# A four-layer graph network: DMA issues of x moved from ScalarE to GpSimd, and four fewer whole pieces in the sets of the last three stages

## The diff under test

The issue of the moves of `x` from GCN1 on, and of the stores from GCN2 on, goes from ScalarE to GpSimd, which has a loop of its own for it. A GpSimd loop waits until both of a panel's transfers have landed (`out_x`) before it passes on the two semaphores (`x_moved`, `x_stored`) that other engines wait for. Piece 5 leaves the whole sets of GCN2 and HYPER, pieces 6 and 8 that of NORMED, each for panels 1 to 3; these 12 pieces are split instead.

```diff
-WHOLE = {..., GCN2: (4, 5, 8, 11), HYPER: (4, 5, 8, 11), NORMED: (6, 7, 8)}
+WHOLE = {..., GCN2: (4, 8, 11), HYPER: (4, 8, 11), NORMED: (7,)}
 BORDER = {
...
-    GCN2: {... "act": {..., 9: (12, 13)},
+    GCN2: {... "act": {..., 9: (12,)},
-    HYPER: {... "act": {..., 8: (9, 10, 11)},
+    HYPER: {... "act": {..., 8: (9, 10)},
...
@@ gpsimd
+            out_x = flag("out_x")
+            def store_x(s, p, dst):
+                pool.wait_ge(flag(f"y_up{s}"), KT * (p + 1))
+                pool.dma_start(dst[place(s, p)], t2[:, :]).then_inc(out_x, 16)
+            def move_x(s, block, src):
+                pool.dma_start(xf[BUF[s]][:, block * KT:(block + 1) * KT, :], rows(src[:, :])).then_inc(out_x, 16)
+            for p in range(PANELS):
+                pool.wait_ge(flag("gcn1_x"), p + 1)
+                move_x(GCN2, place(GCN1, p), t2)
+                pool.wait_ge(out_x, 16 * (p + 1))
+                pool.sem_inc(x_moved[GCN2], 16)
+            for p in range(PANELS):
+                store_x(GCN2, p, x_dram[HYPER])
+                pool.wait_ge(flag("gcn2_g"), p + 1)
+                pool.wait_ge(flag(f"new_x{GCN2}"), p + 1)
+                move_x(HYPER, place(GCN2, p), t1)
+                pool.wait_ge(out_x, 16 * (PANELS + 2 * (p + 1)))
+                pool.sem_inc(x_moved[HYPER], 16)
+                pool.sem_inc(x_stored[GCN2], 16)
+            for p in range(PANELS):
+                store_x(HYPER, p, x_dram[NORMED])
+                pool.wait_ge(flag(f"new_x{HYPER}"), p + 1)
+                move_x(NORMED, place(HYPER, p), t0)
+                pool.wait_ge(out_x, 16 * (3 * PANELS + 2 * (p + 1)))
+                pool.sem_inc(x_moved[NORMED], 16)
+                pool.sem_inc(x_stored[HYPER], 16)
+            for p in range(PANELS):
+                store_x(NORMED, p, out)
+                pool.wait_ge(out_x, 16 * (5 * PANELS + p + 1))
+                pool.sem_inc(x_stored[NORMED], 16)
@@ scalar, finish
 # GCN1, step 9
-                        act.wait_ge(flag("gcn1_x"), p + 1)
-                        move_x(GCN2, place(s, p), t2)
 # GCN2, step 6
-                        store_x(s, p)
 # GCN2, step 13
-                    if q == 13:
-                        act.wait_ge(flag("gcn2_g"), p + 1)
-                        act.wait_ge(flag(f"new_x{s}"), p + 1)
-                        move_x(HYPER, place(s, p), t1)
 # HYPER, step 11
-                    if q == 11:
-                        store_x(s, p)
-                        act.wait_ge(flag(f"new_x{s}"), p + 1)
-                        move_x(NORMED, place(s, p), t0)
 # NORMED, step 9
-                    if q == 9:
-                        store_x(s, p)
```

More of the change, by code:

```diff
@@ L83 @@
 GROUP = 32
-WHOLE = {KNN: tuple(range(9)), GCN1: (), GCN2: (4, 5, 8, 11), HYPER: (4, 5, 8, 11), NORMED: (6, 7, 8)}
+WHOLE = {KNN: tuple(range(9)), GCN1: (), GCN2: (4, 8, 11), HYPER: (4, 8, 11), NORMED: (7,)}
 WHOLE_SECOND = (0, 1, 5, 6, 7, 8, 9, 10, 11)
@@ L93 @@
     KNN: {"pe": {4: (4,), 5: (6,)}, "act": {0: (0,), 5: (5,), 7: (9, 10)}, "dve": {0: (0, 1, 2, 3), 6: (8,), 7: (9, 10)}},
-    GCN2: {"pe": {1: (2,), 5: (6,), 6: (8,)}, "act": {0: (0, 1, 5), 6: (6, 7, 8), 7: (9,), 8: (10, 11), 9: (12, 13)},
+    GCN2: {"pe": {1: (2,), 5: (6,), 6: (8,)}, "act": {0: (0, 1, 5), 6: (6, 7, 8), 7: (9,), 8: (10, 11), 9: (12,)},
            "dve": {0: (4, 5), 6: (6, 7), 7: (9, 10), 8: (11,), 9: (12, 13)}},
-    HYPER: {"pe": {1: (2,), 5: (6,)}, "act": {0: (0, 1, 4, 5, 6), 6: (7,), 7: (8,), 8: (9, 10, 11)},
+    HYPER: {"pe": {1: (2,), 5: (6,)}, "act": {0: (0, 1, 4, 5, 6), 6: (7,), 7: (8,), 8: (9, 10)},
             "dve": {0: (4, 5, 6), 6: (7,), 7: (8,), 8: (9, 10, 11)}},
@@ L531, in store_x @@
                 act.wait_ge(flag(f"y_up{s}"), KT * (p + 1))
-                dst = out if s == NORMED else x_dram[{KNN: GCN2, GCN2: HYPER, HYPER: NORMED}[s]]
-                act.dma_start(dst[bass.ds(place(s, p), 1)].rearrange("o p n -> (o p) n"), t2[:, :]).then_inc(x_stored[s], 16)
+                act.dma_start(x_dram[GCN2][bass.ds(place(s, p), 1)].rearrange("o p n -> (o p) n"), t2[:, :])\
+                   .then_inc(x_stored[s], 16)
             def move_x(s, block, src):
```

## What the kernel has to compute

```python
def lap_mul(A, x):  d = 1 / sqrt(A.sum(-1));  return d[:, None] * (A @ (d[:, None] * x))
# layer 0: smooth x, keep the 4 nearest rows of each row, then lap_mul(S + adj, x) @ W2 + b2
x = layernorm(x + layer0(x, adj))
# layer 1: two graph convolutions
h = relu(adj @ (x @ W1) + b1);  x = layernorm(x + relu(adj @ (h @ W2) + b2))
# layer 2: hyperbolic mean: tanh, artanh and norms of every row around one product with adj
XW = mobius_matvec(W, x);  gamma = 2 / max(1 - sum(XW * XW), 1e-5)
x = layernorm(x + expmap0(relu(logmap0(mean_of(adj @ (gamma * XW), adj @ (gamma - 1))))))
# layer 3: r * ((adj + I) @ (r * (x @ W))), with r = rsqrt(adj.sum(1) + 1e-6)
x = layernorm(x + layer3(x, adj))
```

## Where the time went without the edit

| what | value |
|---|---|
| median of 3 runs | 1606.69 us |
| profiled execution, its span | 1606.02 us, 1604.2 us |
| PE, DVE, ACT, POOL busy over the span | 92%, 76%, 46%, 18% |
| one panel of HYPER (L1343 at 1291.64 to L1343 at 1343.73 in the chain) | 52.1 us |
| one panel of NORMED (L1238 at 1460.36 to L1238 at 1509.62 in the chain) | 49.3 us |
| PE waits from 1070 to 1604 us, all releasers | 6.4 us |
| DVE, ACT busy in 1245 to 1290 us (HYPER) | 39.84, 30.55 of 45 us |
| the chain's last VectorE group (L802) | 1599.61 to 1601.15 us |

### One profiled run, no edit

One profiled execution on the slowest core, in us unless ns is written; L12 is line 12 of the kernel. 1 busy time (PEld: TensorE's weight loads), 2 busy tenths in 40 slices (PEclk: granted clock), 3 DMA queues, 4 the chain that ended last, 5 costly groups with the idle time before them and its releaser, 6 DMA issues.

```text
span 1604.2 us, 17649 instructions
## 1 busy us (share of the span) xinstructions
PE 1481.4 (92%) x5928; PEld 1028.8 (64%) x5928; DVE 1211.2 (76%) x1520; ACT 740.1 (46%) x564; POOL 293.3 (18%) x326
## 2 busy tenths in 40 slices
PE   0658999989999998999999999999999999999996
PEld 0324456756666655555768888877777677767775
DVE  6888747848999985554977786787867888787776
ACT  0000026636656652221447665666646657354443
POOL 0000000016656627777600000000000000000000
PEclk9979999999999999999999999999999999999999
DMA  9997787748898889899789996999979898699992
GB/s 381 421 414 284 282 281 274 290 195 325 335 357 332 360 325 368 326 376 381 264 333 366 373 369 260 391 356 353 373 278 366 333 347 352 255 365 356 347 370 89
DMA packets 84566, 529.60 MB, mean 330 GB/s; under 512 B 12513, under 2 KB 17633, under 8 KB 29857
## 3 DMA queue, kind: packets, MB, share of 16 engines
q1 hardware_dynamic: 61488, 480.28, 76.8%
q10 hardware_dynamic: 14960, 36.18, 6.0%
q0 software_dynamic: 8064, 12.47, 2.6%
HBM read 440.80 MB, written 75.50 MB: 322 GB/s over the span
## 4 chain that ended last, share of the span: by engine, by line
PE 47%; DVE 8%; issue 4%; ACT 2%; POOL 1%; DMA 1%; DVEq 0%; ACTq 0%
PE ps L1247 22%; PE ps L1253 11%; PE ps L1238 10%; DVE low L775 3%; PE ps L1200 2%; ACT high L512 2%; POOL gathered L485 1%; PE ps L1219 1%; DVE t L802 1%; DMA xh<-t 1%; DVE stats L788 1%; PE ps L1205 0%; DVE t L923 0%; PE ps L1194 0%; PE ps L1343 0%
## 5 line engine op out<-in xcount | busy, mean ns | idle before, releaser
L775 DVE TENSOR_TENSOR low<-raw,high 128x2048 fp32r<-128x2048 f32 x225 | 505.7, 2289 | 141.7 <-ACT high L512 139.1
L512 ACT ACTIVATE high<-raw 128x2048 fp32r<-128x2048 f32 x225 | 422.7, 1909 | 131.9 <-PE ps L1253 61.2
L1247 PE MATMUL ps<-high,xh 128*128 128x512 f32 x964 | 309.8, 403 | 4.6 <-ACT high L512 3.7
L1247 PE MATMUL ps<-high,xl 128*128 128x512 f32 x964 | 297.7, 390 | 0.0
L1238 PE MATMUL ps<-raw,xh 128*128 128x512 f32 x632 | 278.6, 595 | 1.1 <-ACT scores L717 1.1
L1253 PE MATMUL ps<-low,xh 128*128 128x512 f32 x964 | 260.4, 392 | 15.3 <-DVE low L775 15.3
L1253 PEld LDWEIGHTS ps<-low,xh 128*128 128x128 f32 x964 | 180.6, 188 | 57.5 <-DVE low L775 20.6
L1247 PEld LDWEIGHTS ps<-high,xh 128*128 128x128 f32 x964 | 179.1, 188 | 54.0 <-issue 13.2
L1238 PEld LDWEIGHTS ps<-raw,xh 128*128 128x128 f32 x632 | 120.1, 191 | 138.2 <-issue 134.6
L1247 PEld LDWEIGHTS ps<-high,xl 128*128 128x128 f32 x964 | 181.0, 188 | 38.2
L717 ACT ACTIVATE scores<-ps 128x1024 f32<-128x1024 f32 x128 | 128.8, 1025 | 84.1 <-PE ps L1424 68.4
(11 more groups left out here) (192 smaller groups left out, 1266.2 us busy)
## 6 DMA issues: line engine op xcount, KB each, us to landing
raw<-at SPq DMA_DIRECT2D x388, 1024.0 KB, 6.2
score_rows<-scores SPq DMA_DIRECT2D x31, 2048.0 KB, 6.6
xh<-t ACTq DMA_DIRECT2D x24, 512.0 KB, 8.2
raw_held<-at SPq DMA_DIRECT2D x8, 1024.0 KB, 13.1
xr<-x_in ACTq DMA_DIRECT2D x12, 512.0 KB, 8.5
x_after<-t ACTq DMA_DIRECT2D x12, 512.0 KB, 6.8
xr<-x_after ACTq DMA_DIRECT2D x12, 512.0 KB, 6.8
scaled_rows<-t ACTq DMA_DIRECT2D x4, 512.0 KB, 7.9
```

Source lines behind the costliest of these rows:

```text
L512: act.activation(high[:, q % HI], raw[:, slot_of(s, q)], ACT.Copy).then_inc(hi_ready, 1)
L775: TT(low[:, slot], raw[:, slot], high[:, q % HI].bitcast(F32), ALU.subtract).then_inc(lo_ready, 1)
L1247: mm(acc(p, i * BANK, BANK), x_part[:, at_tile + j, :], chunk(high[:, q % HI, j], i), start=(q, j) == (0, 0) and x_part is xh[b], stop=False)
```

## Expected

TensorE was taken to bound GCN2 and NORMED, VectorE and ScalarE HYPER's chain. Terms -3.5 - 1.5 + 4.8 + 0.5 = +0.3 us gave about 1607 us, rounded towards the time before: 1606 us, range 1599 to 1613.

## On the chip

The kernel now needs 0.8% more time.

| | before | after |
|---|---|---|
| median of 4 runs | 1606.63 us | 1620.04 us (1614.52 to 1622.0) |
| ratio | | 1.008, 95% interval 1.0063 to 1.0098 |
| profiled execution, its span | 1606.02 us, 1604.2 us | 1614.52 us, 1612.4 us |

The change makes the kernel slower, by about 13 us. The profiled execution of the change is the shortest of its four. The first marks to compare are the starts of GCN2's first transposes: 1034.0 us after, 1037.6 us before. Those 3.6 us come from KNN or ahead of it, where nothing is changed: GpSimd's first gather starts at 592.8 instead of 596.6 us. The same mark lies at 1037.4 to 1041.9 us in the traces of all six experiments. So this profile shows less of the loss than the median does, and the stages are best compared by their own lengths.

The account below looks back on a forecast made before the run.

Parts of the forecast that it names:

- HYPER, forecast +4.8 us: HYPER's chain of VectorE and ScalarE: splitting piece 5 adds a 2.30 us subtraction, perhaps 0.5 us saved; +1.6 us a panel.
- The end, forecast +0.5 us: End of the kernel: the last store is issued by GpSimd instead of ScalarE, allowed +0.5 us.
- NORMED, forecast -3.5 us: NORMED: TensorE bounds it and VectorE has room; six split pieces worth 4.1 us, counted 3.5 because of the DMA share.
- GCN2, forecast -1.5 us: GCN2: TensorE bounds it too, with VectorE less idle; of 2.1 us to gain, 1.5 counted.
- The moved issue within the stages: Within stages: only HYPER's copy of piece 12 going early, without the wait for the move, perhaps 0.5 us saved.
- the prediction's own slow way of 1616 us: GCN2 also falls to VectorE's chain, +1.6 us a panel, while the DMA share keeps NORMED from gaining: about 1616 us.
- The fast way: HYPER: the extra subtraction fits into VectorE's present waits for ScalarE, leaving about 1600 us.

## Looking back

### Why the prediction was wrong

The prediction put four terms together, -3.5 us for NORMED, -1.5 for GCN2, +4.8 for HYPER and +0.5 at the end, and came to no change of note (1606 us, 1599 to 1613). The kernel took 1620.04 us, 0.6 to 1.0% more than before. Two causes carry most of that: the split of piece 5 in HYPER, which made three panels 7.0 us longer, and the last store issued by GpSimd, which made the end 5.1 us longer. Against the forecast the largest misses are NORMED and the end, 4.6 us each, then HYPER, 2.2 us.

- **HYPER, forecast +4.8 us: the mechanism was right, the size too small.** The forecast was that a subtraction of 2.30 us goes into a chain of VectorE and ScalarE work that already set the panel, and that 0.5 us comes back; it put the net at +1.6 us a panel, where these two give 1.8. The 0.5 us came back: from VectorE's last product to TensorE's matmuls it is 5.80 instead of 6.27 us. The first two of the three panels grew by 1.95 and 1.7 us. The third grew by 3.3, for a reason that the forecast did not have: TensorE waited 1.77 us for the low part of piece 12, and behind the wait its granted clock fell, eight matmuls in 3.05 us instead of 1.82. From the end of that wait to the matmuls that close the interval (L1368, before L1343) it was 15.30 us instead of 13.70, 1.6 us more. Three panels together went from 153.5 to 160.5 us, near 3 x 1.8 + 1.6. With piece 5 whole again and all else as in the change they took 152.1 us, and the kernel 1610.48 instead of 1620.04 us.
- **The end, forecast +0.5 us: the term that was mis-sized most, by ten times.** The prediction counted only a later issue, and that part was right: from the end of VectorE's last group until the engine that issued the store goes on behind its landing it is 3.20 instead of 2.68 us. What it left out is GpSimd's closing instruction (DRAIN), which now runs behind that landing. It stands in the records of the trace and in no view: from 1607.49 us on, for 4.65 us. Before, it ran at 770.9 us, long hidden behind the other engines. So from VectorE's last group to the end of the span it is 8.2 instead of 3.1 us. With only the issue moved and the sets of before, the kernel took 1611.75 us against 1606.33, with the same 8.2 us at the end; with the last stage's stores back on ScalarE the end was 3.1 us again and the time 5.5 us lower. In the change GpSimd waits for the landing before it closes; no run shows the end with GpSimd issuing and not waiting.
- **NORMED, forecast -3.5 us: this step failed.** It said that VectorE had room, by its busy time of 33 in 45 us, and that only the DMA share of 0.96 could take some of the gain. The busy share hid the order: the subtraction for piece 8 comes in program order between the variance and the reciprocal of the layer norm, 2.29 us in which that chain stands still, so the low part of piece 9 is late and TensorE waits 1.46 us a panel. From the last matmuls ahead of that wait to the first ones behind it, 1472.45 to 1475.55 us, it takes 3.10 us where the same matmuls of the piece before take 1.36: 1.74 us lost against 1.40 gained by the two pieces. Three panels cost 1.1 us more instead. With piece 6 alone split the panel fell by the full 0.70 us to 48.56; with piece 8 alone split it was 49.61 us, no better than with both. The DMA share was not the limit: in the panels of 48.56 us it was 0.94, and TensorE had no wait in them.
- **GCN2, forecast -1.5 us: right in its way, a little too small.** A panel fell from 50.00 to 49.30 us, the full price difference of one piece, in each of three panels: -2.1 us.
- **The moved issue within the stages** was rightly counted as small. With the issue alone moved, three HYPER panels are 0.9 us shorter, NORMED's first panel is 0.5 us longer, and a panel of GCN2 or a later one of NORMED has the same length to 0.01 us. The Trainium skill, "DMA: Bandwidth & Descriptors", section "Issuing engines are not separate DMA queues", says that starting DMAs from several engines only saves the sequencer time that it takes to start them. The panels here agree, with nothing over 1 us; the end of the kernel, 5.1 us longer, does not.
- **The range** ended at 1613 us, short of the prediction's own slow way of 1616 us. That way had GCN2 falling to VectorE, which did not happen, and NORMED not gaining because of the DMA share; NORMED did not gain, but because of VectorE's order. The end stood in it with 0.5 us. The fast way, in which HYPER's subtraction fits into VectorE's waits, did not happen either.

Open: NORMED's first panel is 0.8 us longer after the change, 0.5 us longer with the issue alone and 0.8 us shorter with the sets alone; no run isolates why. Nor was it settled why KNN's gathers start some microseconds earlier or later in these eight traces (592.8 to 598.8 us); the change does not touch what runs before them.

### What to carry to other kernels

Before giving an in-order engine more work because its busy share is low, find the instruction behind which the new one will stand: here the same 2.3 us cost nothing in one place of a panel (48.56 us) and more than the whole gain in another (49.61 us, against 49.26 before). And before moving a kernel's last transfer to another engine, look at what that engine still has to do after it; keeping only the final stores on ScalarE, undoing the split in HYPER and piece 8 of NORMED turned 1620 into 1602.57 us, a little faster than before (ratio 0.9971, 0.9956 to 0.9985). And when two parts of a change meet in one panel, their prices need not add up: HYPER's third interval grew by 3.3 us, where the sets alone made it 2.2 us longer and the issue alone 0.4 us shorter.

### What the runs showed of the hardware

The closing instruction of GpSimd took 4.65 us in the three kernels in which GpSimd issues the final store, 4.32 us (hidden, at 1427 to 1436 us) in the three where it issues everything but the last stage's stores, and 27.4 us (hidden, at 770.9 us) behind the gathers of the kernel before. The transfer itself is hardly slower: landing took 2.9 us from GpSimd and 2.6 us from ScalarE for the last 512 KB.

TensorE's granted clock fell behind short waits in HYPER. Each of the three kernels with HYPER's piece 5 split has three such stretches there, one a panel, and none of the five with it whole has any there. The timeline after, where the wait is 2.30 us; the four matmuls behind it take 1.73 us and the eight of a whole piece 4.74 us, against 1.07 and 3.59 us ahead of the wait in the same panel (behind NORMED's wait, at full clock, the four take 1.19 us):

```profile
1252.57 3.59 PE L1263 MATMUL ps<-raw,xh 128*128 128x512 f32 x8
...
1257.83 1.07 PE L1278 MATMUL ps<-low,xh 128*128 128x512 f32 x4
...
1260.10 0.61 PE L1272 MATMUL ps<-high,xl 128*128 128x512 f32 x2
1263.01 1.73 PE L1278 MATMUL ps<-low,xh 128*128 128x512 f32 x4 [2.30 <-DVE low L800]
1264.54 4.74 PE L1263 MATMUL ps<-raw,xh 128*128 128x512 f32 x8
```

The windows of the same kernel around this wait and the one of the third panel show a mean granted clock of 0.83 and 0.72 (the column before the DMA share), so part of each stretch was at 1.2 GHz and the rest at 2.4 GHz:

```profile
1258.00:1268.00 10.00, 7.70 (x22) 4.65 (x22) 9.32 (x31) 5.72 (x4) 1.21 (x2) 0.83 0.70 244
```

```profile
1378.00:1384.00 6.00, 5.15 (x16) 4.07 (x17) 6.00 (x4) 0.00 (x0) 0.00 (x0) 0.72 0.54 179
```

In the first two panels the slower matmuls cost little, because TensorE had to wait for the low part of piece 12 all the same. In the third the fall came behind the wait for piece 12 itself, from where TensorE alone stands in the chain, and nothing hid it. With the sets alone changed, the third panel's fall came ahead of piece 12 (the eight matmuls of a whole piece took 5.29 us from 1376.28 us on): from piece 12 to the matmuls that close the interval that kernel took 13.70 us, as before, and the panel grew by 2.2 us instead of 3.3. Why the fall came later in the change is not shown. The Trainium skill, "TensorE: Matmul & The Clock Gate", section "What's actually happening", tells the same two levels and that the lower one follows idleness. The waits of 1.46 us in NORMED, after which the granted clock stayed at 1.00, and one of 2.03 us in HYPER's third panel (1.00 from 1370 to 1378 us) show that not every wait is followed by it.
